# Expert chunks of 490 slots in four tiles of 128, 128, 128 and 106 in place of five of 98

### Which function is being tuned?

```python
buf = jnp.zeros((E * cap + 1, Dx), x.dtype).at[safe].set(x_rep)
buf = buf[:-1].reshape(E, cap, Dx)
z = 2.0 * buf
z = z * jax.lax.rsqrt(jnp.mean(z * z, axis=-1, keepdims=True) + EPS)
z = z * norm_w[:, None, :]
gu = jnp.einsum('ecd,ehd->ech', z, w13)
g, u = jnp.split(gu, 2, axis=-1)
y = buf + ALPHA * jnp.einsum('ech,edh->ecd', jax.nn.silu(g) * u, w2)
y_tok = y.reshape(E * cap, Dx)[didx]
cw = (w.reshape(-1) * keep.astype(w.dtype)).astype(x.dtype)
out = (cw[:, None] * y_tok).reshape(N, TOP_K, Dx).sum(axis=1)
```

### What does the change do?

The slots of a chunk are cut into four tiles instead of five, and slot 128 m + p of a chunk is now in row p of tile m, where slot 5 p + r was in row p of tile r. The load of rows becomes two transfers, one for the three full tiles and one for the last 106 slots. The second layer runs in two groups of two tiles, each with its own bank, and the counts of the semaphores follow. GpSimd fills the rows' buffer with zeros at the start.

```diff
@@ -36,6 +36,8 @@
 CHUNK = 5 * R
 PER_EXPERT = CAP // CHUNK
 CHUNKS = EXPERTS * PER_EXPERT
+TILES = -(-CHUNK // 128)
+TILE = [min(128, CHUNK - 128 * m) for m in range(TILES)]
 ROW = E + 4
 META_N, META_SLOT, META_W = E, E + 1, E + 2
 BIG = float(1 << 20)
@@ -114,7 +116,9 @@
         base = sb("base", [R, EXPERTS])
         nreg = sb("nreg", [R, 2])
         tokid = sb("tokid", [R, 2])
-        slotid = sb("slotid", [R, 5])
+        emptyid = sb("emptyid", [R, 5])
+        slotid = sb("slotid", [128, TILES])
+        slotn = sb("slotn", [128, TILES], I32)
         empty = sb("empty", [R, 5, ROW])
 
 
@@ -180,7 +184,7 @@
         hout = sb("hout", [R, 2, 2, E])
 
 
-        rows = sb("rows", [R, 2, 5, ROW])
+        rows = sb("rows", [128, 2, TILES, ROW])
         zT = sb("zT", [128, 2, 3, CHUNK], F16)
         w13t = sb("w13t", [128, 2, 4, 2 * HID], F16)
         w2t = sb("w2t", [128, 2, 2, 4, E], F16)
@@ -190,11 +194,11 @@
         sg = raw[:, 0:2 * CHUNK].rearrange("p (k s) -> p k s", k=2)
         a32 = raw[:, 2 * CHUNK:4 * CHUNK].rearrange("p (k s) -> p k s", k=2)
         act = X[:, 0:8 * CHUNK].bitcast(F16).rearrange("p (c n k s) -> p c n k s", c=2, n=2, k=4)
-        yout = stream[:].rearrange("p a b -> p (a b)")[0:R, 0:10 * E].rearrange("p (c r e) -> p c r e", c=2, r=5)
-        isfirst = sb("isfirst", [R, 2, 5])
-        eq = sb("eq", [R, 3, 5])
-        desti = sb("desti", [R, 2, 5, 1], I32)
-        cw = sb("cw", [R, 2, 5])
+        yout = stream[:].rearrange("p a b -> p (a b)")[:, 0:2 * TILES * E].rearrange("p (c r e) -> p c r e", c=2, r=TILES)
+        isfirst = sb("isfirst", [128, 2, TILES])
+        eq = sb("eq", [128, 3, TILES])
+        desti = sb("desti", [128, 2, TILES, 1], I32)
+        cw = sb("cw", [128, 2, TILES])
 
 
         banks = ctx.enter_context(nc.psum_tensor("banks", [128, 8, 512], F32))
@@ -453,8 +457,10 @@
 
 
             def load_rows(c, pc):
-                sp.dma_start(rows[:, pc], BUF[bass.ds(c * CHUNK, CHUNK), :].rearrange("(p r) c -> p r c", p=R)
+                full = TILES - 1
+                sp.dma_start(rows[:, pc, 0:full], BUF[bass.ds(c * CHUNK, 128 * full), :].rearrange("(r p) c -> p r c", p=128)
                              ).then_inc(rows_in[pc], 16)
+                sp.dma_start(rows[0:TILE[full], pc, full], BUF[bass.ds(c * CHUNK + 128 * full, TILE[full]), :]).then_inc(rows_in[pc], 16)
 
             for p in (0, 1):
                 sp.wait_ge(scattered[p], 64 * (IMAGES // 2))
@@ -472,7 +478,7 @@
 
 
             for p in (0, 1):
-                sp.wait_ge(y_out[p], 80 * (CHUNKS // 2))
+                sp.wait_ge(y_out[p], 16 * TILES * (CHUNKS // 2))
             pieces = 8
             rows_out = out.rearrange("b t e -> (b t) e")
             for k in range(pieces):
@@ -544,14 +550,14 @@
 
             def ft(c, pc):
 
-                wait(pe, rows_in[pc], 16 * ((c - pc) // 2 + 1) if isinstance(c, int) else c * 8 + (16 - 8 * pc))
+                wait(pe, rows_in[pc], 32 * ((c - pc) // 2 + 1) if isinstance(c, int) else c * 16 + (32 - 16 * pc))
                 if not (isinstance(c, int) and c == 0):
                     wait(pe, zt_a, c)
                     wait(pe, zt_b, c)
-                for m in range(5):
-                    r16 = rows[:, pc, m, 0:E].bitcast(F16)
+                for m, size in enumerate(TILE):
+                    r16 = rows[0:size, pc, m, 0:E].bitcast(F16)
                     for n, col in enumerate((0, 256, 128)):
-                        mm = pe.transpose(zbank[:, 512 * n + R * m:512 * n + R * m + R], r16[:, col:col + 128], id16[0:R, 0:R])
+                        mm = pe.transpose(zbank[:, 512 * n + 128 * m:512 * n + 128 * m + size], r16[:, col:col + 128], id16[0:size, 0:size])
                 mm.then_inc(ft_done, 1)
 
             def unit13(v, pc):
@@ -734,15 +740,15 @@
             def rows_y(c, pc, pe_):
 
                 pe.wait_ge(a_lo, 4 * c + 3)
-                for u, tiles in enumerate(((0, 1), (2, 3), (4,))):
-                    pe.wait_ge(y_ev, 3 * c + max(u - 1, 0))
+                for u, tiles in enumerate(((0, 1), (2, 3))):
+                    pe.wait_ge(y_ev, 2 * c)
                     for k in range(4):
                         if u == 0 and k == 3:
                             pe.wait_ge(a_lo, 4 * c + 4)
                         for n, m in enumerate(tiles):
-                            o = banks[0:R, 6 + (pc + u) % 2, E * n:E * n + E]
+                            o = banks[0:TILE[m], 6 + u, E * n:E * n + E]
                             for ap, wp in ((0, 0), (1, 0), (0, 1)):
-                                mm = pe.matmul(o, act[:, pc, ap, k, R * m:R * m + R], w2t[:, pe_, wp, k, :],
+                                mm = pe.matmul(o, act[:, pc, ap, k, 128 * m:128 * m + TILE[m]], w2t[:, pe_, wp, k, :],
                                                start=(n == 0 and k == 0 and ap == 0 and wp == 0),
                                                stop=(k == 3 and wp == 1), skip_group_check=True)
                     mm.then_inc(y_done, 1)
@@ -924,13 +930,14 @@
                     high_a(4 * c + 4, 1 - pc, 0)
 
                 if not (isinstance(c, int) and c < 2):
-                    wait(sc, y_out[pc], 40 * c - 40 * pc)
+                    wait(sc, y_out[pc], 8 * TILES * c - 8 * TILES * pc)
                 sc.wait_ge(meta_ready, 2 * (c + 1))
-                for u, tiles in enumerate(((0, 1), (2, 3), (4,))):
-                    sc.wait_ge(y_done, 3 * c + u + 1)
+                for u, tiles in enumerate(((0, 1), (2, 3))):
+                    sc.wait_ge(y_done, 2 * c + u + 1)
                     for n, m in enumerate(tiles):
-                        ev = sc.activation(yout[:, pc, m, :], banks[0:R, 6 + (pc + u) % 2, E * n:E * n + E], ACT.Copy,
-                                           scale=cw[:, pc, m:m + 1])
+                        size = TILE[m]
+                        ev = sc.activation(yout[0:size, pc, m, :], banks[0:size, 6 + u, E * n:E * n + E], ACT.Copy,
+                                           scale=cw[0:size, pc, m:m + 1])
                     ev.then_inc(y_ev, 1)
 
             over_chunks(sc, chunk)
@@ -1248,8 +1255,11 @@
 
             own(po.memset(empty[:], 0.0))
             own(po.iota(iotai[:, 10:15], pattern=[[1, 5]], base=0, channel_multiplier=5))
-            own(po.tensor_copy(slotid[:], iotai[:, 10:15]))
-            po.tensor_scalar(empty[:, :, META_N], slotid[:], float(N), None, ALU.add).then_inc(fill_ready, 1)
+            own(po.tensor_copy(emptyid[:], iotai[:, 10:15]))
+            po.tensor_scalar(empty[:, :, META_N], emptyid[:], float(N), None, ALU.add).then_inc(fill_ready, 1)
+            own(po.iota(slotn[:], pattern=[[128, TILES]], base=0, channel_multiplier=1))
+            own(po.tensor_copy(slotid[:], slotn[:]))
+            own(po.memset(rows[:], 0.0))
             own(po.memset(halfneg[:], -0.5))
             own(po.memset(ones32[:], 1.0))
             own(po.memset(ones16[:], 1.0))
@@ -1360,19 +1370,19 @@
                 own(po.tensor_tensor(eq[:, 0, :], eq[:, 1, :], rows[:, pc, :, META_W + 1], ALU.mult))
                 own(po.tensor_tensor(eq[:, 2, :], eq[:, 2, :], eq[:, 0, :], ALU.add))
                 if not (isinstance(c, int) and c < 2):
-                    wait_first(po, y_out[pc], 40 * c - 40 * pc)
+                    wait_first(po, y_out[pc], 8 * TILES * c - 8 * TILES * pc)
                 po.tensor_copy(desti[:, pc, :, 0], rows[:, pc, :, META_N]).then_inc(meta_ready, 1)
                 po.tensor_scalar(cw[:, pc, :], eq[:, 2, :], 1.0 / (W13S * W2S), None, ALU.mult).then_inc(meta_ready, 1)
 
             meta(0, 0)
 
             def chunk(c, pc, i, e, pe_, nxt, unit):
-                wait_first(po, y_ev, 3 * c + 3)
+                wait_first(po, y_ev, 2 * c + 2)
                 wait_first(po, meta_ready, 2 * (c + 1))
 
-                wait_first(po, y_out[1 - pc], 40 * (c + pc))
-                for m in range(5):
-                    po.indirect_dma_start(SUM, bass.IndirectOffsetOnAxis(ap=desti[:, pc, m, :], axis=0), yout[:, pc, m, :], None,
+                wait_first(po, y_out[1 - pc], 8 * TILES * (c + pc))
+                for m, size in enumerate(TILE):
+                    po.indirect_dma_start(SUM, bass.IndirectOffsetOnAxis(ap=desti[0:size, pc, m, :], axis=0), yout[0:size, pc, m, :], None,
                                           bounds_check=N + CHUNK - 1, oob_is_err=True, compute_op=ALU.add).then_inc(y_out[pc], 16)
                 if nxt is not None:
                     meta(c + 1, 1 - pc)
```

### What does the profiler show before the change?

The page is one execution under the profiler, slowest core; times in us unless marked ns, Lnnn a source line. Parts: engine busy times, 40 slices in busy tenths (PEclk is TensorE's granted clock), DMA queues, the critical chain, the costliest instruction groups (busy, mean ns, idle before and its releaser), DMA issues.

```text
span 3946.7 us, 114125 instructions
## 1 busy us (share of the span) xinstructions
PE 3531.4 (89%) x34976; PEld 2998.7 (76%) x34976; DVE 2914.9 (74%) x10920; ACT 2704.1 (69%) x8224; POOL 2231.8 (57%) x4063
## 2 busy tenths in 40 slices
PE   4489999999999999999999999999979999999994
PEld 2278888888888888888888888889846666666663
DVE  4469999988999999998899898989944444444431
ACT  1158888878888888887788888878735455455542
POOL 0036566665665656665566566656646666566664
PEclk8689999999999999999999999999989999999997
DMA  6682112112121111211212112111023333333334
GB/s 196 221 296 66 45 35 52 35 40 47 35 52 35 42 45 35 52 35 37 49 35 48 39 35 52 35 36 38 16 48 64 60 58 60 58 64 60 61 54 123
DMA packets 209004, 245.99 MB, mean 62 GB/s; under 512 B 37897, under 2 KB 188346, under 8 KB 204666
## 3 DMA queue, kind: packets, MB, share of 16 engines
q1 hardware_dynamic: 155258, 195.48, 17.9%
q0 software_dynamic: 53248, 43.84, 7.7%
HBM read 161.21 MB, written 87.61 MB: 63 GB/s over the span
## 4 chain that ended last, share of the span: by engine, by line
PE 35%; DVE 27%; issue 18%; POOL 11%; ACT 3%; DMA 2%; DVEq 1%; SPq 1%; POOLq 1%; ACTq 0%
POOL SUM L1375 7%; PE banks L650 7%; PE banks L606 5%; PE banks L588 4%; DVE PT L1018 4%; PE banks L542 4%; DVE L L1010 3%; DVE banks L996 3%; PE banks L745 3%; PE banks L614 3%; DVE L L1007 2%; PE banks L634 2%; PE banks L627 2%; DVE OT L1180 2%; DVE nm L996 1%
## 5 line engine op out<-in xcount | busy, mean ns | idle before, releaser
L1288 POOL TENSOR_SCALAR P<-P,rinv,nreg 98x98 f32<-98x98 f32 (+1 forms) x1536 | 806.0, 533 | 782.5 <-DVE rinv L1035 779.2
L1375 POOL DMA_INDIRECT SUM<-stream,desti x320 | 523.0, 1634 | 352.6 <-issue 337.8
L650 PE MATMUL banks<-wo,OT 128*98 128x192 f16 x6912 | 642.7, 248 | 20.3 <-DVE OT L1180 19.8
L852 ACT ACTIVATE P<-banks,nm 98x98 f32<-98x98 f32 (+1 forms) x1536 | 569.0, 376 | 132.7 <-DVE nm L996 129.1
L606 PE MATMUL banks<-XT,L 128*98 128x98 f16 (+1 forms) x7680 | 633.6, 230 | 1.9 <-DVE L L1010 1.9
L833 ACT ACTIVATE L<-xT,q 128x196 f16<-128x196 f32 x1536 | 617.7, 452 | 9.5
L650 PEld LDWEIGHTS banks<-wo,OT 128*98 128x98 f16 x6912 | 586.0, 125 | 40.4 <-DVE OT L1180 34.1
L542 PE MATMUL banks<-zT,w13t 128*128 128x490 f16 x2560 | 575.6, 372 | 19.3 <-DVE w2t L978 11.5
L588 PE MATMUL banks<-wtok,X 96*98 96x192 f32 x2048 | 546.9, 376 | 0.7 <-DVE hbuf L1079 0.7
L1200 DVE TENSOR_TENSOR raw<-banks,raw 128x490 f32<-128x490 f32 x256 | 171.2, 669 | 483.2 <-ACT raw L893 477.0
L606 PEld LDWEIGHTS banks<-XT,L 128*98 128x98 f16 x7680 | 520.0, 126 | 2.9 <-DVE L L1010 2.3
(11 more groups left out here) (194 smaller groups left out, 6576.0 us busy)
## 6 DMA issues: line engine op xcount, KB each, us to landing
X<-x SPq DMA_DIRECT2D x384, 189.0 KB, 3.9
stream<-L_attn_wte SPq DMA_DIRECT2D x28, 1344.0 KB, 8.2
BUF<-empty SPq DMA_DIRECT2D x64, 375.2 KB
rows<-BUF SPq DMA_DIRECT2D x64, 375.2 KB
SUM<-hout SPq DMA_DIRECT2D x64, 147.0 KB
out<-SUM SPq DMA_DIRECT2D x8, 1176.0 KB, 18.0
r<-L_ffn_w SPq DMA_DIRECT2D x64, 96.0 KB
SUM<-stream,desti POOLq DMA_INDIRECT x320, 3.4
```

The source lines that it names most:

```text
L650: mm = pe.matmul(o, OT[:, p, op, k, R * half:R * half + R], wo[:, wp, 3 * q + k, :], start=(q == 0 and half == 0 and k == 0 and (op, wp) = ...
L852: sc.activation(P[:, h % 4, cols], banks[0:R, h % 2, cols], ACT.Exp, bias=nm[:, h % 2, half:half + 1], scale=-1.0, accum_out=sums[:, h % 4 ...
L1288: po.tensor_scalar(P[:, h % 4, cols], P[:, h % 4, cols], rinv[:, h % 4, half:half + 1], nreg[:, half:half + 1], ALU.mult, ALU.mult).then_i ...
L1375: po.indirect_dma_start(SUM, bass.IndirectOffsetOnAxis(ap=desti[:, pc, m, :], axis=0), yout[:, pc, m, :], None, bounds_check=N + CHUNK - 1 ...
```

### What were the times without the change?

| | before |
|---|---|
| median of 3 runs, us | 3926.43 (3924.16 to 3936.04) |
| profiled execution, us | 3948.49 |
| its span, us | 3946.7 |
| busy over the span, us | PE 3531.4, PEld 2998.7, DVE 2914.9, ACT 2704.1, POOL 2231.8 |
| busy from 3000 to 3400 us (expert stage) | PE 370.38, PEld 249.50, DVE 171.26, ACT 206.14, POOL 249.94 |
| granted clock of TensorE in that stretch | 1.00 |
| GpSimd's first and last scatter into SUM, start us | 2918.8 and 3909.9 |
| scatter into SUM, issue to landing, us | median 3.4 |

### What was predicted before the run?

GpSimd's chain bounds the 15.4 us expert-stage chunk; afterwards TensorE at 13.2 us, 13.8 likeliest with part given back. 1.6 us less over 64 chunks, 103 us, and about 2 us at the end give 3822 us, range 3788 to 3880.

### Faster or slower?

New time over old: 1.0159, so slower.

The changed kernel takes 3990.33 us (median of 4 runs, 3980.7 to 3998.95) against 3925.3 us before: ratio 1.0159, 95% interval 1.0128 to 1.019. It is 65 us slower by the medians and 62 us by the ratio, where 104 us less had been forecast.

A forecast was written before the change was run, and what follows sets the result against it.

The forecast's parts named there:

- The scatters, priced alike: Expert stage, GpSimd: four scatters at 1.9 us each (7.6 us), if 128 rows cost what 98 do; chain about 12.8 us.
- a scatter of 128 rows may also cost more: Expert stage: if a scatter's cost went wholly by the row, GpSimd's chain would stay at about 14.5 us per chunk.
- The start "costs a few microseconds at most": Start of the kernel: the added fill of rows costs a few microseconds at most.
- The removed work: Expert stage: no fifth tile, so about 2.1 us of wait and matmuls, one eviction and one 1.9 us scatter go.
- The row load, priced at 0.4 us per chunk for its small pieces: Expert stage: load margin before transposes about 3.5 us, transfers now of 784-byte rows; 0.4 us per chunk allowed.
- The other side: Small-row transfers land over 3 us later, TensorE waits for each chunk's rows, kernel about 3,945 us; chance of slower 0.03.

### Why was the prediction wrong?

It forecast 104 us less (3822 us, 3788 to 3880). The kernel takes 3990.3 us, 65 us more than before. The main cause is the last tile of 106 rows: with tiles of 126, 126, 126 and 112 rows and nothing else changed the kernel takes 3866.2 us, 124 us less, and is faster than before (ratio 0.9832). The second cause is three operations added at GpSimd's start: with these behind the first stage the changed kernel takes 3929.4 us, level with before (ratio 0.9985). With both mended it takes 3816.8 us (ratio 0.9703).

- **The scatters, priced alike.** The prediction let each of the four scatters cost GpSimd 1.9 us and had no term for a landing; only "a scatter of 128 rows may also cost more" was allowed for. This step failed, and it had the wrong tile in view. The 128-row scatters cost GpSimd 1.55 to 1.62 us, as those of 98 rows did. The 106-row one took 2.7 us to issue in the median and landed 7.9 to 11.2 us after its start (before: 4.5 us at most). Its 742 = 14 x 53 filler packets and the pace of its rows fit two shares of 53 rows. Whether the long shares or the fillers cost more was not taken apart. In about every second chunk GpSimd then waits for that landing, 106 us in 700, and TensorE's clock stands at 1.2 GHz for 96 us of the expert stage in place of 9 us. The expert stage takes 988 us in place of 864: from 3000 to 3700 us TensorE had about 1.2 us more idle time per chunk and 0.7 us more of slower matmuls. Mending the scatter while the load of 106 rows stays takes 80 us of these 124.
- **The start "costs a few microseconds at most".** This step failed too. With three operations added at GpSimd's start, the second copy of a power operation in the loop over images takes 1.11 us in place of 0.71 us, with some small ones behind it. With nothing but these three operations added, the kernel before took 3984.8 us, where it takes 3934.4 us beside it (ratio 1.0112). By the ratios of the three pairs of runs that differ in these operations, they cost 44 to 68 us. The cost shows on TensorE almost wholly as slower matmuls: its idle time from 300 to 2850 us is 142 us before and 147 us after, and its clock stood at 1.2 GHz for 116 us of the first stage in place of 48 us. Over eight profiled kernels the five with the slow operation had a first stage of 2,580 to 2,630 us with 65 to 177 us at the low clock, the three with the fast one 2,547 to 2,562 us with 17 to 48 us. What makes the operation slow isn't shown; the addresses of the data and the operations' own time are ruled out. Nor is it shown by a run of its own that TensorE's longer wait for it (0.9 us in place of 0.5 us once per pair of images) is what lowers the clock, or why the same slow operation goes with 65 us in one kernel and 177 us in another.
- **The removed work.** This step held: without the fifth tile TensorE was to set the pace at 13.2 us per chunk, 13.8 with what is given back. With tiles of 126, 126, 126 and 112 rows a chunk takes 13.5 us, with TensorE busy for 681 of 700 us. The stage got 127 us shorter (991 to 864), where 103 had been forecast. That the kernel with both causes mended comes within 6 us of the 3822 forecast is in part luck, as the gain was priced 24 us low.
- **The row load, priced at 0.4 us per chunk for its small pieces.** The cause was wrong. Pieces of 784 bytes cost next to nothing (TensorE waited 1.3 us for rows in 700 us with 112 rows in the last tile). The load of 106 rows costs 44 us over the stage when the scatters are good (908 against 864 us), 0.7 us per chunk.
- **The other side.** The way in which it was to end slower, row loads landing over 3 us later so that TensorE waits in each chunk and the kernel takes 3,945 us, came in part: the last packet of a chunk's rows came 1.7 us later in the median, and TensorE waited 52 us for rows from 3000 to 3700 us, about 1.2 us per chunk. But the larger brake was a scatter's landing, and the first stage's part was left out. That the kernel ended slower is no success of this way.

### What carries over to other kernels?

Choose the number of rows of a transfer by its divisors, not only by its size: four tiles of 126, 126, 126 and 112 rows gave an expert stage of 864 us where 128, 128, 128 and 106 gave 988 us, with the same bytes and the same count of transfers. Look at each tile's landing by itself: a median of 3.6 us hid one transfer in four that took up to 11. And when a change adds instructions ahead of a long loop, compare the loop's unchanged operations in the two traces copy by copy; put one-time work behind the loop where it can wait.

### What did the runs show of the hardware?

- Scatters of 98, 112, 126 and 128 rows had 14, 0, 18 and 0 fillers of 8 bytes and landed after 3.3 to 3.7 us in the median; those of 106 rows had 742 and landed after 7.9 to 11.2 us. The Trainium skill, page "DMA: Bandwidth & Descriptors", section "Why a DMA increments its semaphore by 16 and not by 1", has the rule of the largest divisor up to 16; by that rule, the trace agrees for all five sizes (14, 16, 14, 16 and 2 engines). The load of 106 rows fits it too: its last packets went out in pairs, one pair each 34 ns, and a chunk's rows ended 1.7 us later.
- A GpSimd operation on 98 x 2 elements took 0.71 or 1.11 us, and one on 98 x 384 took 1.00 or 1.18 us, depending on whether three operations that run once stood ahead of the loop. That went with 44 to 68 us of a kernel of 3,930 us.
- Changes of a few tenths of a microsecond in TensorE's waits went with far more time at the low clock than they lasted: in the first stage 5 us more idle time and 68 us more at 1.2 GHz. But the length of the waits alone doesn't tell how much: from 3000 to 3700 us the changed kernel waited 52 us for rows and had 65 us at the low clock, the same kernel with its last load cut into 96 and 10 rows waited 57.5 us and had 20.5 us, and tiles of 126 with a load of 106 rows waited 30 us and had 3.4 us.
